# Transposing attention probabilities with the DMA crossbar instead of TensorE

### Which function is being tuned?

```python
def gnn(x, spatial, edge, Wq, Wk, Wv, Wout):      # x is layernorm(x), 2048 x 256; spatial = edge = adj
    q = (x @ Wq).reshape(h, n, d)                 # h = 8 heads, n = 2048, d = 256
    k = (x @ Wk).reshape(h, n, d)
    v = (x @ Wv).reshape(h, n, d)
    a = jnp.einsum('hnd,hmd->hnm', q, k) * scale
    a = a + spatial + edge
    a = softmax(where(spatial == 0, -1e6, a))     # and 0 where spatial == 0
    out = jnp.einsum('hnm,hmd->hnd', a, v)
    return out.transpose(1, 0, 2).reshape(n, h * d) @ Wout

x = x + gnn(layernorm(x), adj, adj, Wq, Wk, Wv, Wout)
x = x + ffn(layernorm(x))                         # 8 experts, the best 2 of them, exact gelu
```

### Which lines change?

The exponential is taken twice: once into f16 (`p_hi`), once into f32 (`logits`) with the row sum. VectorE subtracts the two into `p_lo` for the whole row of 2048 columns. Two transposing DMAs of the queue of SyncE move `p_hi` and `p_lo` into `pT_hi` and `pT_lo`, which now have two slots of a whole tile. The value products of tile i run behind the scores of tile i+2: 32 matmuls with the hi half, then 16 with the lo half, all of 256 columns into one group of PSUM, so that the copy of the lo sum and its addition go. The first pair of blocks of the next head is projected around the value products of the last tile.

```diff
 # SyncE
+            def load_bias(unit, t, k):
+                sp.wait_ge(negmax_ready, unit + 1 + BIAS_SLOTS)
+                own_wait(sp)
+                sp.dma_start(bias[:, k], bias_dram[t]).then_inc(bias_loaded[k], 16)
+            def transpose_probs(unit, k):
+                sp.wait_ge(p_hi_ready, unit + 1)
+                sp.wait_ge(weighed, unit + 1)
+                own_wait(sp)
+                sp.dma_start_transpose(pT_hi[:, k], p_hi[:, k]).then_inc(pT_hi_moved[k], 16)
+                sp.wait_ge(p_lo_ready, unit + 1)
+                own_wait(sp)
+                sp.dma_start_transpose(pT_lo[:, k], p_lo[:, k]).then_inc(pT_lo_moved[k], 16)
...
+            def head(h, last):
+                with sp.Fori(0, NT // 2 - 1) as c:
                     for k in range(2):
+                        load_bias(NT * h + 2 * c + k, 2 * c + (k + 2), k)
+                        transpose_probs(NT * h + 2 * c + k, k)
...
 # TensorE
-            def transpose_probs(g, par, group, last_tile=False):
-                if not last_tile:
-                    pe.wait_ge(pT_split, group + 1)
-                for b in range(4):
-                    mm = nc.tensor.transpose(pT_bank(g, last_tile)[:, b * P:(b + 1) * P],
-                                             logits[:, par, g * BANK + b * P:g * BANK + (b + 1) * P], ident[:])
-                mm.then_inc(pT_ready, 1)
...
+            def weigh(unit, par):
+                o = bank(OUT0 + par)[:, 0:D]
+                moved = 8 * unit + (16 - 8 * par)
+                pe.wait_ge(rows_added, unit + 1)
+                pe.wait_ge(pT_hi_moved[par], moved)
+                own_wait(pe)
+                for t in range(NT):
+                    nc.tensor.matmul(o, pT_hi[:, par, t], vo[:, t, 0], start=(t == 0), stop=False)
+                    nc.tensor.matmul(o, pT_hi[:, par, t], vo[:, t, 1], start=False, stop=False)
+                pe.wait_ge(pT_lo_moved[par], moved)
+                own_wait(pe)
+                for t in range(NT):
+                    mm = nc.tensor.matmul(o, pT_lo[:, par, t], vo[:, t, 0], start=False, stop=(t == NT - 1))
+                mm.then_inc(weighed, 1)
...
+                for s in range(2):
+                    scores(ub + s, s)
...
+                with pe.Fori(1, NT // 2 - 1) as pair:
                     for k2 in range(2):
+                        scores(ub + 2 * pair + k2, 2 * pair + k2)
+                        weigh(ub + 2 * pair + (k2 - 2), k2)
+                scores(ub + NT - 2, NT - 2)
+                weigh(ub + NT - 4, 0)
+                scores(ub + NT - 1, NT - 1)
...
+                weigh(ub + NT - 3, 1)
+                weigh(ub + NT - 2, 0)
...
+                    for n in range(6):
+                        project(h + 1, 0, n)
+                weigh(ub + NT - 1, 1)
+                if not last:
+                    for n in range(6, 8):
+                        project(h + 1, 0, n)
 # ScalarE
+            def exp_row(par, unit, used_before=True):
                 act.wait_ge(negmax_ready, unit + 1 + BIAS_SLOTS)
+                if used_before:
+                    act.wait_ge(pT_hi_moved[par], 8 * unit - 8 * par)
+                own_wait(act)
+                nc.scalar.activation(p_hi[:, par], logits[:, par], ACT.Exp, bias=negmax[:, par:par + 1],
+                                     scale=1.0).then_inc(p_hi_ready, 1)
                 nc.scalar.activation(logits[:, par], logits[:, par], ACT.Exp, bias=negmax[:, par:par + 1],
                                      scale=1.0, accum_out=rowsum[:, par:par + 1]).then_inc(probs_ready, 1)
 # VectorE
+            def split_probs(par, unit, used_before=True):
+                dve.wait_ge(probs_ready, unit + 1)
+                if used_before:
+                    dve.wait_ge(pT_lo_moved[par], 8 * unit - 8 * par)
+                own_wait(dve)
+                nc.vector.tensor_tensor(p_lo[:, par], logits[:, par], p_hi[:, par], ALU.subtract).then_inc(p_lo_ready, 1)
...
+                def step(i, par, masks=False, done=True, normed=True, used_before=True):
+                    if masks:
+                        mask(i + 1, 1 - par, True)
+                    split_probs(1 - par, ub + i - 1, used_before)
+                    if last and normed:
+                        second_norm(i - 4, par)
+                    if done:
+                        finish(i - 3, 1 - par)
+                    row_scale(1 - par, ub + i - 1)
+                    bias_row(i, par)
```

More of the change, by code:

```diff
@@ L37 @@
 SCORE_BANKS_FREE = 2
-PT_BANKS = 2
-PT_SLOTS = 4
+XT_BANK = 4
 BIAS_SLOTS = 2
+PT_SLOTS = 2
 OUT_BANKS = 2
@@ L178, in graph_attention_moe @@
         probs_ready = sem("probs_ready")
[L179 to L183, removed]
+        p_hi_ready = sem("p_hi_ready")
+        p_lo_ready = sem("p_lo_ready")
+        pT_hi_moved = [sem(f"pT_hi_moved{i}") for i in range(PT_SLOTS)]
+        pT_lo_moved = [sem(f"pT_lo_moved{i}") for i in range(PT_SLOTS)]
+        weighed = sem("weighed")
         norm_steps = sem("norm_steps")
@@ L319, in _, with store_bias @@
             load_rows(1)
[L323 to L331, removed]
+            def store_bias(t, k):
+                sp.wait_ge(bias_made, t + 1)
+                own_wait(sp)
+                sp.dma_start(bias_dram[t], bias[:, k]).then_inc(bias_stored[k], 16)
@@ new lines, in _ @@
+            store_bias(0, 0)
+            load_adj(1, 0)
+            with sp.Fori(0, NT // 2 - 2) as c:
+                store_bias(2 * c + 1, 1)
+                load_adj(c + 1, 1)
+                transpose_probs(2 * c, 0)
+                store_bias(2 * c + 2, 0)
+                load_adj(c + 2, 0)
+                transpose_probs(2 * c + 1, 1)
+            store_bias(NT - 3, 1)
+            load_adj(NT // 2 - 1, 1)
+            transpose_probs(NT - 4, 0)
+            store_bias(NT - 2, 0)
@@ L332, in _ @@
+            transpose_probs(NT - 3, 1)
+            store_bias(NT - 1, 1)
             for k in range(2):
                 sp.wait_ge(bias_stored[k], 8 * NT)
-            def load_bias(h):
-                with sp.Fori(0, NT // 2) as c:
-                    for k in range(2):
-                        sp.wait_ge(negmax_ready, NT * h + 2 * c + k + 1)
-                        own_wait(sp)
-                        sp.dma_start(bias[:, k], bias_dram[2 * c + k]).then_inc(bias_loaded[k], 16)
+            for k in range(2):
+                load_bias(NT - 2 + k, k, k)
+                transpose_probs(NT - 2 + k, k)
@@ L344, in _ @@
+            def head(h, last):
+                with sp.Fori(0, NT // 2 - 1) as c:
+                    for k in range(2):
+                        load_bias(NT * h + 2 * c + k, 2 * c + (k + 2), k)
+                        transpose_probs(NT * h + 2 * c + k, k)
+                for k in range(2):
+                    if not last:
+                        load_bias(NT * h + (NT - 2 + k), k, k)
+                    transpose_probs(NT * h + (NT - 2 + k), k)
             with sp.Fori(1, H - 1) as h:
@@ L347, in _ @@
                 load_rows(h + 1)
-                load_bias(h)
-            load_bias(H - 1)
+                head(h, False)
+            head(H - 1, True)
             sp.wait_ge(experts_picked, 1)
-            sp.wait_ge(pT_ready, 4 * H * NT)
+            sp.wait_ge(p_lo_ready, H * NT)
             sp.wait_ge(logits_ready, 2 * H * NT + 2)
@@ L427, in graph_attention_moe, with projected @@
         PROJ = 4 * C
-        def projected(c, k2, n):
-            src = bank(3 * k2 + n if n < 3 else OUT0 + k2).rearrange("p (k n) -> p k n", k=2)
+        ORDER = ((0, 0), (0, 1), (0, 2), (1, 0), (1, 1), (1, 2), (0, 3), (1, 3))
+        def projected(pair, n):
+            k2, what = ORDER[n]
+            src = bank(n if n < 6 else OUT0 + k2).rearrange("p (k n) -> p k n", k=2)
+            c = 2 * pair + k2
             cols = bass.ds(c * RB, RB)
             t = bass.ds(2 * c, 2)
-            if n == 0:
+            if what == 0:
                 return src, vT_hi[:, k2], vT_lo[:, k2], 1.0 / W_SCALE
-            if n == 1:
+            if what == 1:
                 return src, kT_hi[:, :, cols], kT_lo[:, :, cols], K_SCALE / W_SCALE
-            if n == 2:
+            if what == 2:
                 return src, qT_hi[:, :, cols], qT_lo[:, :, cols], Q_SCALE / W_SCALE
@@ L473, in transpose_rows, with project @@
                 mm.then_inc(xT_ready, 1)
-            def project(h, pair, k2):
+            def project(h, pair, n):
                 base = h * PROJ + pair * 8
+                k2, what = ORDER[n]
                 c = 2 * pair + k2
[L479 to L483, removed]
+                pe.wait_ge(proj_split, base + n + 1)
+                if what < 3:
+                    pe.wait_ge(w_split, 3 * pair + what + 1)
                     for d in range(DC):
@@ L486, in project @@
                             cols = bass.ds(c * RB + d * P, P)
-                            mm = three(bank(b)[:, d * RB:(d + 1) * RB], w_hi[:, n, k, cols], w_lo[:, n, k, cols],
```

(205 more changed lines are left out.)

78 lines of the change are left out of this document (22 added, 56 removed).

### Where does the old version spend its time?

The page is one execution under the profiler, slowest core; times in us unless marked ns, Lnnn a source line. Parts: engine busy times, 40 slices in busy tenths (PEclk is TensorE's granted clock), DMA queues, the critical chain, the costliest instruction groups (busy, mean ns, idle before and its releaser), DMA issues.

```text
span 2107.3 us, 40612 instructions
## 1 busy us (share of the span) xinstructions
PE 2077.0 (99%) x13521; PEld 1363.9 (65%) x13521; DVE 1195.5 (57%) x2358; ACT 828.0 (39%) x1270; POOL 131.6 (6%) x80
## 2 busy tenths in 40 slices
PE   7999999999999999999999999999999999998999
PEld 6566676667666676667666676667666676665666
DVE  7766655555555555555555555555545556666644
ACT  5433444344433444344433343344334343334322
POOL 1444200000000000000000000000000000011200
PEclk9999999999999999999999999999999999999999
DMA  6644202221222202221222202221222102222000
GB/s 209 236 163 171 108 24 100 80 80 45 80 80 80 84 21 100 80 80 45 80 80 81 83 21 98 80 80 45 80 80 89 71 26 94 80 80 81 11 10 21
DMA packets 37278, 170.21 MB, mean 81 GB/s; under 512 B 3444, under 2 KB 15750, under 8 KB 18822
## 3 DMA queue, kind: packets, MB, share of 16 engines
q1 hardware_dynamic: 37254, 169.90, 22.3%
HBM read 151.01 MB, written 18.87 MB: 81 GB/s over the span
## 4 chain that ended last, share of the span: by engine, by line
PE 97%; DVE 2%; issue 1%; ACT 0%; POOL 0%; DVEq 0%; POOLq 0%; ACTq 0%
PE psum L530 21%; PE psum L462 18%; PE psum L464 18%; PE psum L463 18%; PE psum L532 11%; PE psum L519 11%; DVE w_parts L816 0%; DVE pT_lo L1079 0%; PE psum L471 0%; DVE wo_lo L816 0%; DVE pT_hi L1077 0%; DVE w_parts L822 0%; DVE bias L923 0%; DVE vo L878 0%; DVE vT_lo L878 0%
## 5 line engine op out<-in xcount | busy, mean ns | idle before, releaser
L530 PE MATMUL psum<-vo,pT_hi 128*128 128x512 f16 x2048 | 692.9, 379 | 0.2
L703 ACT ACTIVATE pT_hi<-psum 128x512 f16<-128x512 f32 x512 | 301.7, 594 | 784.3 <-PE psum L519 783.9
L532 PE MATMUL psum<-vo,pT_lo 128*128 128x256 f16 x2048 | 558.2, 273 | 0.0
L900 DVE TENSOR_TENSOR pT_lo<-psum,pT_hi 128x512 f16<-128x512 f32 x512 | 352.6, 690 | 356.4 <-ACT pT_hi L703 356.3
L462 PE MATMUL psum<-k_mem,q_mem 128*128 128x512 f16 x1024 | 388.5, 379 | 0.0
L463 PE MATMUL psum<-k_mem,q_mem 128*128 128x512 f16 x1024 | 388.3, 379 | 0.0
L464 PE MATMUL psum<-k_mem,q_mem 128*128 128x512 f16 x1024 | 388.3, 379 | 0.0
L530 PEld LDWEIGHTS psum<-vo,pT_hi 128*128 128x128 f16 x2048 | 200.4, 98 | 183.9 <-DVE pT_lo L900 1.6
L519 PEld LDWEIGHTS psum<-ident,logits 128*128 128x128 f32 x2048 | 253.5, 141 | 93.9 <-DVE pT_lo L900 1.9
L519 PE MATMUL psum<-ident,logits 128*128 128x128 f32 x2048 | 305.9, 273 | 0.0
L697 ACT ACTIVATE logits<-logits,negmax 128x2048 f32<-128x2048 f32 x128 | 255.4, 1995 | 63.5 <-DVE negmax L895 63.5
(11 more groups left out here) (116 smaller groups left out, 1940.3 us busy)
## 6 DMA issues: line engine op xcount, KB each, us to landing
bias<-bias_tiles SPq DMA_DIRECT2D x112, 1024.0 KB, 4.8
adj_raw<-in_adj SPq DMA_DIRECT2D x16, 1024.0 KB, 6.8
bias_tiles<-bias SPq DMA_DIRECT2D x16, 1024.0 KB, 4.8
x_raw<-in_x SPq DMA_DIRECT2D x8, 256.0 KB, 2.7
rows<-in_x SPq DMA_DIRECT2D x2, 1024.0 KB, 8.6
logits<-in_L_ffn_w SPq DMA_DIRECT2D x8, 256.0 KB, 3.7
bias<-in_L_ffn_w SPq DMA_DIRECT2D x8, 256.0 KB, 6.5
logits<-in_L_gnn_Wk SPq DMA_DIRECT2D x3, 512.0 KB, 13.4
```

The lines of the kernel that those rows point to most:

```text
L530: nc.tensor.matmul(bank(OUT0 + par), pT_hi[:, g, sl], vo[:, t].rearrange("p a d -> p (a d)"), start=(t == 0), stop=False)
L532: mm = nc.tensor.matmul(bank(OUT0 + par)[:, D:2 * D], pT_lo[:, g, sl], vo[:, t, 0], start=False, stop=(t == NT - 1))
L703: nc.scalar.activation(pT_hi[:, g], pT_bank(g, last_tile), ACT.Copy).then_inc(pT_hi_ready, 1)
L900: nc.vector.tensor_tensor(pT_lo[:, g], pT_bank(g, last_tile), pT_hi[:, g], ALU.subtract).then_inc(pT_split, 1)
```

### What were the times without the change?

| | |
|---|---|
| Time, median of 3 runs | 2110.19 us (2109.86 to 2110.53) |
| Span of the profiled execution | 2107.3 us |
| TensorE busy | 2077.0 us (99%), 13521 matmuls |
| VectorE busy | 1195.5 us (57%) |
| ScalarE busy | 828.0 us (39%) |
| Chain that ended last | PE 97%, DVE 2% |
| DMA | 170.21 MB, mean 81 GB/s |
| L519, transposes of the probabilities | 2048, busy 305.9 us |
| L916, update of a tile's output rows (VectorE) | 484 ns |
| L889, second form of the biased maximum (VectorE) | 1224 ns |

### Did it help?

Faster: a run takes 3.6% less time than it did.

The changed kernel takes 2033.43 us (median of 4 runs, 2031.78 to 2034.1) against 2110.03 us before on the same chip: a ratio of 0.9638, 95% interval 0.9626 to 0.965. It is faster, by 77 us; the forecast was 162 us. The profiled execution has a span of 2031.5 us.

The account below looks back on a forecast made before the run. TensorE, busy 99% of the span, was taken to bound the kernel; a second loop was about as long. 2110 - 209 + 40 + 14 = 1955 us, put at 1948 us since heads may hide a little; range 1905 to 2250.

Parts of the forecast that it names:

- 1.75 us a tile: On TensorE, the four f32 transposes of 0.44 us leave each tile: 224 us over 128 tiles.
- the value products at 5.2 us: On TensorE, 48 matmuls of 256 columns per tile cost what 16 of 512 and 16 of 256 did.
- the forecast's 1.63 us a tile: Saving in every tile at a period of 10.5 us: 209 us over 128 tiles.
- the loop up to 10.3 us: VectorE and ScalarE, per tile: two exponentials, split, row update with small operations, two biased maxima; as long as TensorE's 10.4.
- 10.5 as the period of a tile: All 128 tiles: time taken per tile, from TensorE's 10.4 us and the second loop's about 10.3 us.
- 5 us more for the start of a head: TensorE has nothing to fill it while each head's first tile goes round the loop: 40 us over 8 heads.
- The second norm: In the last head, it adds about 1 us to the loop of 14 tiles: 14 us.
- the forecast's sum of 1955 us: Whole kernel: 2110 less 209 saved, plus 40 for head starts and 14 for the last head.
- The feared crossbar: Transposing DMAs take over 6 us each, queue period some 13.5 us, kernel about 2330 us; slower by over 0.2%: 0.30.

### Why was the prediction right in direction and twice too large in size?

**The main cause.** The transposes did leave TensorE as forecast: a tile needs 10.42 us of it and not 12.13. But the same change placed the split of one tile on VectorE ahead of the biased maxima of the next, and so closed a loop through two engines: maximum, two exponentials on ScalarE, split, row update, next maximum. TensorE waited for that loop at the start of every head, then again in every further tile of the first head and in nearly every one of the last. With only the order on VectorE changed (maxima first), and every other instruction kept, the kernel took 1914.6 us and not 2033.4. This loop therefore costs 119 us (33 in the first head, 45 in the six middle ones, 41 from the last head on), more than the 77 us that the change gained in all.

**TensorE's side: right.** The forecast took 1.75 us a tile off and left the value products at 5.2 us although they became 48 matmuls of 256 columns. Measured: 5.17 us of scores and 5.25 us of value products. With the order changed a middle head took 210.5 us, 26.1 less than before the change, and the forecast's 1.63 us a tile makes 26.1.

**The middle heads: the place of the loop wrong, the start mis-sized.** The forecast added the loop up to 10.3 us (4.2 exponentials, 2.4 split, 1.1 small operations, 2.6 maxima), took 10.5 as the period of a tile and 5 us more for the start of a head. The loop measured 10.63 (4.62, 2.20, 1.07, 2.74); most of what is missing is the passing between VectorE and ScalarE. It was not the period of these heads: TensorE's scores started every 10.42 us without a wait from the fourth tile on, because they ran 3.1 us behind the maxima that free their banks, and 0.2 us a tile did not use that up in one head. That 10.5 lay so near 10.42 is luck. The start took a wait of 4.97 us, as forecast, and then 12 matmuls at half clock (granted clock 0.50), 2.50 us more, which the forecast put at nothing. So a middle head gained 18.6 us where the forecast implies 16 x 1.63 - 5 = 21.1: 15 us short over six heads.

**The first head: missed, the largest error.** The step that failed is the use of the same 10.5 us for all 128 tiles. In the first head GpSimd adds the adjacency to the masks, 5.53 us a tile. The old split read PSUM and took 0.69 us even beside it; the new one reads both operands from SBUF and finished 2.15 us after GpSimd each time, so it lasted 5.5 us instead of 2.29, on the loop. The period was 13.7 us, and the head took 262.0 us: 25.6 more than before, not 21 less, so 47 us off. With GpSimd's addition cut to 16 columns the split fell to 2.29 us, this head to 220.9 us and the kernel to 1984.25 us. The Trainium skill, page "SBUF — State Buffer", section "Who interferes with whom", states that a DVE instruction with two SBUF inputs contends with a GpSimd instruction that reads SBUF. The trace agrees: 5.5 against 2.29 us, while the biased maxima, with one operand in PSUM, kept their 1.22 and 1.28 us beside the same GpSimd instruction.

**The last head: mis-sized.** The second norm was put at about 1 us on the loop. From the split's end to the next maximum the loop went from 1.07 to 3.40 us, because the row statistics stand there too and most of the small operations wait for the one ahead. The period was 13.0 us where the forecast's 10.5 + 1 made 11.5. From this head's first tile to the end the kernel took 9 us more than before, where the forecast implies 12 less: 21 us.

Ahead of the first tile the kernel lost 1 us, where the forecast had 5 for that head's start. 47 + 15 + 21 - 4 = 79 us is the distance from the forecast's sum of 1955 to 2033 us, within 1 us.

**The feared crossbar: not the cause.** The forecast's way to a slower kernel was a transpose of over 6 us, at 2330 us, beyond its own range up to 2250. It lands in 4.3 to 4.9 us. With the lo transpose cut to one sixteenth the kernel took 2034.04 us, the same as with it whole. Nor would a landing of over 6 us by itself have set such a pace: with the maxima moved first, the hi half landed in 7.5 us and a middle tile took 10.42 us.

### What carries over to other kernels?

When an operation is moved off the busiest engine, draw the loop that the new order of waits closes through the others, stage by stage, and compare it with the new, shorter floor; here one line moved on VectorE was worth 119 us, more than the change itself. Look at each stage's start, and at how far the limiting engine runs behind the loop: a loop 0.2 us longer than TensorE's tile cost nothing in heads of 16 tiles, while its first turn cost 7.5 us in each. An operation whose input moves from PSUM to SBUF must be checked against what GpSimd does at that moment. Stages with extra work (here the first and last of eight heads) need their own period, since small operations that were free beside a slower engine land on the loop.

### What did the runs show of the hardware that was not expected?

- Moving 512 KB through the crossbar takes all 16 DMA engines about 2.8 us, an estimate: packets took 58.3% of 2031.5 us after and 22.3% of 2107.3 us before, and the 714 us between them divided by 256 transposes is 2.79 us. With the lo transposes cut to a sixteenth the share fell to 41.1%, which makes 2.9 us for each 512 KB left out. For plain traffic the kernel before shows 470 us for 170.2 MB, 2.8 us per MB. A transposed byte takes about twice the engines' time of a plain one. Two transposes and one bias load make some 8.5 us per tile, by this estimate. At a period of 10.42 us the measured share in a middle head was 0.92, or 9.6 us a tile, so a period below that is not to be expected; no run tried one.
- A wait of 4.97 us cost 2.5 us more through the clock: the granted clock went from 1.00 to 0.50 (1.2 GHz) and 12 matmuls ran at 0.427 us apart instead of 0.2155. The Trainium skill, page "TensorE: Matmul & The Clock Gate", section "HAM oscillation — how this bites in real kernels", describes matmuls that start cold after a wait for data; the trace agrees, with these numbers, here for a wait on VectorE.
- VectorE beside GpSimd was held back whole, not slowed in part: each of the 28 splits that overlapped GpSimd's addition, 14 in the changed kernel and 14 with the maxima moved first, ended 2.14 to 2.16 us after that instruction did, whether it had started 2.0 or 3.1 us after it. A whole split takes 2.29 us alone.
